# Two rows of a symmetric product multiplied ahead of two others, and four reloads issued ahead of the phase's last four products

## The chip, the cores and the metric

The kernel runs on one core of a Trainium2 chip. The metric is the device time of one execution in microseconds; the number quoted for a kernel is the median of its runs. One further execution is taken with the hardware profiler on, and all rows below come from it. Its engines are named as in the profile: PE is TensorE's matrix work and PEld its weight loads, DVE is VectorE, ACT is ScalarE, POOL is GpSimd, SP is SyncE, which issues nearly all DMAs here. A small q behind an engine means its sequencer.

## The reference

For each of 8 graphs (batches) of 2048 nodes with 64 channels, `adj` is a 2048 x 2048 matrix of f32 (16 MB), and two layers follow one another:

```
Ws = 0.5 * (adj + adj^T);  A = sigmoid(U @ U^T)          # U is 2048 x 16
K  = Ws * A;  d = rsqrt(max(K.sum(-1), 1e-12))
x1 = layernorm(x + w_scale * (d * K * d^T) @ x)           # first layer: K is symmetric
x2 = layernorm(x1 + adj^T @ (x1 @ weight) + bias)         # second layer: adj itself, not K
```

The first layer needs K, the second needs the untouched `adj`.

## The kernel before, in words

A matrix is held in SBUF as 16 row blocks of 128 rows ("row 0" to "row 15"), each 128 partitions x 2048 columns. Rows 6 to 15 have one buffer each, rows 0 to 5 (`EARLY`) have two, for odd and even batches. The columns are in four groups g of four blocks (512 columns).

**Build.** K is symmetric, so only the chunks on and below the diagonal are computed: a chunk (j, g) is row j at column group g with g <= j // 4, as far as the diagonal. `build_chunk` (L481) transposes the blocks of the other rows on PE, `gate_chunk` (L502) computes U @ U^T, ACT takes the sigmoid (L740), DVE adds the transposed part (L856) and multiplies (L867), and writes K over `adj` in the row's buffer. Rows that were built have lost their `adj` where K stands.

**Mix (first layer).** `mix_plan` is a list of steps, written by hand, that PE, ACT, DVE and SP all walk through in its order. PE multiplies z = d * x with K, in two phases: phase 0 yields columns 0 to 7, phase 1 columns 8 to 15. ("rows", phase, [i, ...]) is one product (L564) per row i, two f32 halves of 512 columns, each of which shows as two matmuls in the trace. Where K isn't stored, since it lies above the diagonal, ("turn", ...) transposes it on PE (`turn_k`, L546) and ACT copies it to a tile `kt` or, within the diagonal group, into the row (L764). In phase 0 only rows 0 to 3 use a turned tile, for their second half. ("leave", phase) is ACT's copy of the finished phase out of PSUM (L769), which waits for the last product by `y_ready`. ("chunks", ...) are the first chunks of the next batch's build. ("norm", phase) is the first normalization on DVE (17 instructions in a chain, the last L934), and ("turn_y",) the transposes ahead of it (L603).

**Reloads.** ("free", rows, lo, hi) is SP's step: it waits until the turns and the stored-row products before it in the plan are done (`kt_ready`, `slot_done`), and, from the step "leave" on, for `y_ready`; then it loads the columns lo to hi of these rows of `adj` again (`load_again`, L380), 512 KB for 8 column blocks and 256 KB for 4. A batch has 24 of them: rows 8 to 15 in the midst of phase 0, rows 4 to 7 and then 0 to 3 after phase 0, rows 12 to 15 in phase 1, and rows 8 to 11 after it.

**Window (second layer and next build).** `piece` (L617) multiplies x1 with the reloaded rows, in the order `SPREAD` = 6, 7, 4, 5, 0, 8, 9, ..., 15, 1, 2, 3. When the last piece of a row is done (`row_used`), SP loads the next batch's row into the buffer (`load_next`, L336, 1 MB); the chunks of the next batch are built between the pieces. The first chunk of row j waits for that load (`adj_in`). After the last batch there is no next build, and the second layer runs in three parts (`last_piece`, L697) in the same order of rows, with the second half of the first normalization in between.

SP issues its DMAs in program order on one queue, and each wait holds back all behind it.

Of the kernel before, what the change touches and what calls it, by code (L numbers as in the profile page):

```python
# [67 lines left out]
def diagonal(i):  # L68

    return ("diagonal", i, list(range(i + 1, CHUNK * (i // CHUNK) + CHUNK)))  # L70


def above(g, i):

    return ("above", i, list(range(CHUNK * g, CHUNK * g + CHUNK)))


def mix_plan():

    def diagonals(i):
        return ("turn", [[diagonal(i), diagonal(i + 2)], [diagonal(i + 1), diagonal(i + 5)],
                         [diagonal(i + 4), diagonal(i + 6)]])

    def turn(*units):  # L90
        return ("turn", [[above(g, i)] for g, i in units])

    return [diagonals(0), turn((2, 0), (3, 0), (2, 1)), turn((3, 1), (2, 2), (3, 2)), ("spread_out",),
            ("rows", 0, [8, 9, 10, 11]), ("weight",),
            ("rows", 0, [12, 4]), ("rows", 1, [0, 1, 2]),
            turn((2, 3), (3, 3), (2, 4)), turn((3, 4), (2, 5), (3, 5)), ("chunks", [0, 1]),
            ("rows", 0, [13, 14, 15]), ("rows", 1, [3, 4, 5]),
            turn((2, 6), (3, 6), (2, 7)), turn((3, 7), (1, 0), (1, 1)), ("free", range(8, 16), 0, 8), ("chunks", [2]),
            ("rows", 0, [5]), ("rows", 1, [6, 7]), ("rows", 0, [0, 1]),
            turn((1, 2), (1, 3), (3, 8)), turn((3, 9), (3, 10), (3, 11)), ("chunks", [3]),  # L100
            ("rows", 0, [6, 7, 2, 3]), ("leave", 0),
            ("free", [4, 5, 6, 7], 0, 8), ("free", [0, 1, 2, 3], 0, 4),
            diagonals(8), ("turn_y",), ("norm", 0),
            ("rows", 1, [15, 8, 12, 13, 14]), ("free", [12, 13, 14, 15], 8, 16),
            ("rows", 1, [9, 10, 11]), ("leave", 1), ("norm", 1)]
# [27 lines left out]
def graph_layers(nc, x, adj, u, w_scale, weight, bias, out):  # L133
# [4 lines left out]
    chunks = build_chunks(T)  # L138
    NCH = len(chunks)
    plan_of_mix = mix_plan()  # L140
    entries = [entry for step in plan_of_mix if step[0] == "turn" for entry in step[1]]
    units = [unit for entry in entries for unit in entry]
# [944 lines left out]
```

## Time and profile before

| | us |
|---|---|
| median of 3 runs | 870.47 |
| lowest, highest | 869.03, 870.78 |
| the profiled execution: its time | 872.58 |
| its span, from the first to the last instruction | 870.7 |
| PE busy | 834.6 (96%) |
| DVE, ACT, POOL busy | 569.6, 317.7, 247.6 |
| DMA, adjacency and other loads | 226.65 MB, 71.8% of 16 engines |

The span is 1.9 us shorter than the execution's time, and the median is 2.1 us below it. PE's granted clock was 1.00 (2.4 GHz) nearly throughout; the mean over the span is 0.995. A batch takes some 103 us. Where an engine's idle time is given, the name behind the arrow is what ended it. The rows that the argument rests on stand two sections below.

### The profile page before, as it was taken

The page shows a single profiled execution, that of the slowest core. Times are in us where ns is not written, and L with a number is a line of the kernel's source. Part 1 is how long each engine was busy: PE and PEld are TensorE (multiplying, and loading weights), DVE is VectorE, ACT ScalarE, POOL GpSimd, SP SyncE. Part 2 cuts the span into 40 slices and gives each one's busy share as a digit, 9 for nine tenths or more (in the row PEclk, how much of TensorE's full clock was granted, in tenths as well). Part 3 has the DMA queues.
Part 4 walks back from the last instruction along what each step waited for, and adds up shares of the span by engine and source line. Part 5 has one row for each costly group of instructions (what it writes and reads, how often), then busy time and mean ns, then how long its engine had stood idle before and what let it go on. Part 6 is the DMA issues. An engine that isn't in the chain of part 4 may idle for free.

```text
span 870.7 us, 13615 instructions
## 1 busy us (share of the span) xinstructions
PE 834.6 (96%) x4904; PEld 423.1 (49%) x4904; DVE 569.6 (65%) x1548; ACT 317.7 (36%) x672; POOL 247.6 (28%) x163
## 2 busy tenths in 40 slices
PE   4899999999999999999989999999999999999996
PEld 3454445553455534555335544455445553455533
DVE  4981379646796378863778637875489646896246
ACT  4563233441334423434234332353234441444300
POOL 1520048200580007700256003740048100670000
PEclk9999999999999999999999999999999999999998
DMA  8990988659867698568965689765997759850861
GB/s 335 420 340 16 354 333 287 240 176 369 303 218 290 213 375 281 181 271 274 384 221 192 245 301 373 260 230 173 361 338 258 291 172 371 303 168 2 270 237 24
DMA packets 79841, 227.56 MB, mean 261 GB/s; under 512 B 38688, under 2 KB 38816, under 8 KB 63392
## 3 DMA queue, kind: packets, MB, share of 16 engines
q1 hardware_dynamic: 79328, 226.65, 71.8%
q8 instruction: 39, 0.64, 0.3%
q14 instruction: 26, 0.21, 0.1%
q10 hardware_dynamic: 448, 0.07, 0.0%
HBM read 222.50 MB, written 4.19 MB: 260 GB/s over the span
## 4 chain that ended last, share of the span: by engine, by line
PE 84%; DMA 10%; DVE 3%; SPq 1%; issue 1%; POOL 0%; ACT 0%; DVEq 0%
PE ps_a L564 24%; PE ps_o L617 21%; DMA rows<-in_adj 10%; PE ps_t L546 9%; PE ps_t L481 7%; PE ps_c L546 4%; PE ps_c L481 4%; PE ps_a L502 3%; PE ps_o L697 2%; PE ps_v L502 2%; PE ps_o L628 2%; PE ps_v L603 1%; PE ps_o L481 1%; PE ps_c L522 1%; SPq L336 1%; PE ps_c L510 1%
## 5 line engine op out<-in xcount | busy, mean ns | idle before, releaser
L454 POOL TENSOR_TENSOR shared<-shared,rows 128x1024 f32<-128x1024 f32 (+7 forms) x140 | 226.2, 1616 | 496.7 <-ACT shared L786 444.6
L617 PE MATMUL ps_o<-rows,xs 128*64 128x512 f32 x896 | 215.0, 606 | 1.3 <-issue 0.9
L740 ACT ACTIVATE ps_a<-ps_a 128x512 f32<-128x512 f32 (+2 forms) x188 | 89.4, 518 | 251.0 <-PE ps_a L502 251.0
L564 PE MATMUL ps_a<-rows,shared 128*64 128x512 f32 x640 | 176.4, 600 | 0.0
L856 DVE TENSOR_TENSOR rows<-rows,ps_t 128x512 f32<-128x512 f32 (+3 forms) x195 | 111.5, 608 | 29.3 <-PE ps_t L481 29.3
L481 PEld LDWEIGHTS ps_t<-ident,rows 128*128 128x128 f32 x669 | 73.1, 143 | 85.9 <-issue 57.8
L617 PEld LDWEIGHTS ps_o<-rows,xs 128*64 128x64 f32 x896 | 56.5, 137 | 111.4 <-issue 111.4
L867 DVE SCALAR_TENSOR_TENSOR rows<-rows,ps_a 128x512 f32<-128x512 f32 (+2 forms) x188 | 106.9, 604 | 2.2 <-ACT ps_a L740 0.8
L481 PE MATMUL ps_t<-ident,rows 128*128 128x128 f32 x669 | 98.5, 285 | 9.5 <-DMA rows<-in_adj 4.9
L564 PEld LDWEIGHTS ps_a<-rows,shared 128*64 128x64 f32 x640 | 50.1, 136 | 92.0 <-issue 85.2
L764 ACT COPY shared<-ps_t 128x512 f32<-128x512 f32 x64 | 34.5, 595 | 146.8 <-PE ps_t L546 146.8
L546 PE MATMUL ps_t<-ident,rows 128*128 128x128 f32 x640 | 87.8, 280 | 0.0
L546 PEld LDWEIGHTS ps_t<-ident,rows 128*128 128x128 f32 x640 | 68.3, 140 | 34.9 <-issue 31.1
L564 PE MATMUL ps_a<-kt_more,shared 128*64 128x512 f32 x256 | 82.2, 592 | 0.0
L856 DVE TENSOR_TENSOR rows<-rows,ps_o 128x128 f32<-128x128 f32 (+3 forms) x28 | 13.1, 485 | 93.1 <-PE ps_o L481 93.0
L867 DVE SCALAR_TENSOR_TENSOR rows<-rows,ps_v 128x512 f32<-128x512 f32 (+1 forms) x94 | 59.9, 638 | 11.1 <-ACT ps_v L740 10.2
L481 PE MATMUL ps_c<-ident,rows 128*128 128x128 f32 x349 | 55.7, 278 | 7.9 <-DMA rows<-in_adj 7.7
L856 DVE TENSOR_TENSOR rows<-rows,ps_c 128x512 f32<-128x512 f32 (+1 forms) x88 | 55.7, 633 | 6.0 <-PE ps_c L481 5.9
L925 DVE TENSOR_TENSOR square<-ps_v,d_out 128x512 f32<-128x512 f32 x16 | 11.1, 692 | 70.3 <-PE ps_v L603 70.3
L740 ACT ACTIVATE ps_v<-ps_v 128x512 f32<-128x512 f32 (+1 forms) x94 | 52.2, 555 | 9.6 <-PE ps_v L502 9.5
L502 PE MATMUL ps_a<-u_right,u_left 128*128 128x512 bf16 (+2 forms) x188 | 51.7, 356 | 0.3 <-DVE rows L867 0.2
L546 PE MATMUL ps_c<-ident,rows 128*128 128x128 f32 x320 | 50.1, 279 | 0.0
(126 smaller groups left out, 846.5 us busy)
## 6 DMA issues: line engine op xcount, KB each, us to landing
rows<-in_adj SPq DMA_DIRECT2D x128, 1024.0 KB, 7.0
rows<-in_adj SPq DMA_DIRECT2D x128, 512.0 KB, 7.8
rows<-in_adj SPq DMA_DIRECT2D x64, 256.0 KB, 9.0
xs<-in_x SPq DMA_DIRECT2D x8, 512.0 KB, 6.8
out<-xs SPq DMA_DIRECT2D x7, 512.0 KB, 3.8
out<-xs SPq DMA_DIRECT2D x2, 128.0 KB, 2.1
out<-xs SPq DMA_DIRECT2D x4, 64.0 KB, 1.7
rows<-in_L_gnn_U SPq DMA_DIRECT2D x1, 128.0 KB, 2.2
```

The lines of the kernel that those rows point to most:

```text
L454: pool.tensor_tensor(acc, acc, rows[:, place(j, par), lo * P:hi * P], ALU.add).then_inc(acc_step, 1)
L481: last = pe.transpose(into[:, k * P:(k + 1) * P], rows[:, place(i, par), j * P:(j + 1) * P], ident[:, :])
L502: pe.matmul(gated(b, c), u_left[:, j * P:(j + 1) * P], u_right[:, g * CW:g * CW + w], start=True, stop=True).then_inc(gate_ready, 1)
L546: last = pe.transpose(turn_banks[e % 3][:, lane * P:(lane + 1) * P], rows[:, place(j, par), i * P:(i + 1) * P], ident[:, :])
L564: product = pe.matmul(ps_a[C * half:C * half + C, phase, :], z[:, i], moving, start=first, stop=True, skip_group_check=True)
L617: last = pe.matmul(ps_o[C * q:C * q + C, h, :], xs[:, par, m, :], rows[:, place(m, par), g * CW:(g + 1) * CW], start=(m == spread_order[0] ...
L628: last = pe.matmul(ps_o[:, h, k * P:(k + 1) * P], ut[:, h, k * P:(k + 1) * P], weight2[:, :], start=True, stop=True, skip_group_check=True)
L697: last = pe.matmul(last_banks[n][C * q:C * q + C, 0:(hi - lo) * P], xs[:, 1, m, :], rows[:, place(m, 1), g * CW + lo * P:g * CW + hi * P], ...
L740: act.activation(gated(b, c), gated(b, c), ACT.Sigmoid).then_inc(gate_done, 1)
L764: act.copy(to, turn_banks[e % 3][:, lane:lane + w]).then_inc(kt_done, 1)
L856: dve.tensor_tensor(k, k, banked(turn_banks, b, c), ALU.add).then_inc(sum_done, 1)
L867: dve.scalar_tensor_tensor(k, k, 1.0, gated(b, c), ALU.mult, ALU.mult, accum_out=row_sums[:, j, g:g + 1]).then_inc(k_done, 1)
```

## The change

Phase 0 multiplied rows 4 and 5 earlier and rows 6 and 7 among its last four; this is turned round. The reload of rows 6 and 7 (8 column blocks) and of rows 0 and 1 (4 column blocks) then no longer depends on the last four products, and gets a step of its own ahead of them. What is left of the old step is the reload of 4, 5, 2 and 3.

```diff
-            ("rows", 0, [12, 4]), ("rows", 1, [0, 1, 2]),
+            ("rows", 0, [12, 6]), ("rows", 1, [0, 1, 2]),
...
-            ("rows", 0, [5]), ("rows", 1, [6, 7]), ("rows", 0, [0, 1]),
+            ("rows", 0, [7]), ("rows", 1, [6, 7]), ("rows", 0, [0, 1]),
             turn((1, 2), (1, 3), (3, 8)), turn((3, 9), (3, 10), (3, 11)), ("chunks", [3]),
-            ("rows", 0, [6, 7, 2, 3]), ("leave", 0),
-            ("free", [4, 5, 6, 7], 0, 8), ("free", [0, 1, 2, 3], 0, 4),
+            ("free", [6, 7], 0, 8), ("free", [0, 1], 0, 4),
+            ("rows", 0, [4, 5, 2, 3]), ("leave", 0),
+            ("free", [4, 5], 0, 8), ("free", [2, 3], 0, 4),
```

Lines after it are one higher than before (L380 becomes L381). On SP, the DMAs of one batch from the reload of rows 8 to 15 to that of rows 12 to 15, with what each waits for, before:

```order
L380 DMA rows<-in_adj 128x1024 [waits slot_done,kt_ready]
L380 DMA rows<-in_adj 128x1024 x7
L380 DMA rows<-in_adj 128x1024 [waits y_ready,slot_done,kt_ready]
L380 DMA rows<-in_adj 128x1024 x3
L380 DMA rows<-in_adj 128x512 [waits y_ready,slot_done,kt_ready]
L380 DMA rows<-in_adj 128x512 x3
L380 DMA rows<-in_adj 128x1024 [waits y_ready,slot_done,kt_ready]
L380 DMA rows<-in_adj 128x1024 x3
```

The same place after:

```order
L381 DMA rows<-in_adj 128x1024 [waits slot_done,kt_ready]
L381 DMA rows<-in_adj 128x1024 x7
L381 DMA rows<-in_adj 128x1024 [waits slot_done,kt_ready]
L381 DMA rows<-in_adj 128x1024
L381 DMA rows<-in_adj 128x512 [waits slot_done,kt_ready]
L381 DMA rows<-in_adj 128x512
L381 DMA rows<-in_adj 128x1024 [waits y_ready,slot_done,kt_ready]
L381 DMA rows<-in_adj 128x1024
L381 DMA rows<-in_adj 128x512 [waits y_ready,slot_done,kt_ready]
L381 DMA rows<-in_adj 128x512
L381 DMA rows<-in_adj 128x1024 [waits y_ready,slot_done,kt_ready]
L381 DMA rows<-in_adj 128x1024 x3
```

Two loads of 512 KB and two of 256 KB stand right behind the eight of rows 8 to 15 and wait for `slot_done` and `kt_ready` alone; the other four keep the wait for `y_ready`. The number of DMAs is the same. On PE the instructions stand in the same order with the same shapes. This is the stretch from the last two turns to the turn behind the phase, in both kernels (line numbers of before); the new step waits for the second pair of L546 rows here, and the old one for the last L564 row:

```order
L546 MATMUL ps_t<-ident,rows 128x128 x8
L546 MATMUL ps_c<-ident,rows 128x128 x4
L546 MATMUL ps_t<-ident,rows 128x128 x8
L546 MATMUL ps_c<-ident,rows 128x128 x4
L481 MATMUL ps_o<-ident,rows 128x128 x4
L502 MATMUL ps_o<-u_right,u_left 128x512
L564 MATMUL ps_a<-rows,shared 64x512 x4
L564 MATMUL ps_a<-shared 64x512
L564 MATMUL ps_a<-rows,shared 64x512
L564 MATMUL ps_a<-shared 64x512
L564 MATMUL ps_a<-rows,shared 64x512
```

The first four products' halves (x4) are those of rows 6 and 7 before and of rows 4 and 5 after; nothing else moved on PE.

## Rows read from the trace of the kernel before

**Rows 1.** The page: PE's busy time, and the chain by engine.

```profile
PE 834.6 (96%) x4904; PEld 423.1 (49%) x4904; DVE 569.6 (65%) x1548; ACT 317.7 (36%) x672; POOL 247.6 (28%) x163
...
PE 84%; DMA 10%; DVE 3%; SPq 1%; issue 1%; POOL 0%; ACT 0%; DVEq 0%
```

**Rows 2.** Waits of PE from 60 us on: total us, times, longest.

```profile
PE ps_c L481 <- DMA rows<-in_adj: 7.4, 8, 2.2
PE ps_o L697 <- DMA rows<-in_adj: 1.2, 2, 1.0
```

**Rows 3.** Timeline of PE (start, us, what, idle before): row 8, first and sixth window.

```profile
125.20 0.66 PE L481 MATMUL ps_c<-ident,rows 128*128 128x128 f32 x4 [1.03 <-DMA rows<-in_adj]
...
645.28 0.66 PE L481 MATMUL ps_c<-ident,rows 128*128 128x128 f32 x4 [0.33 <-DMA rows<-in_adj]
```

**Rows 4.** The same: row 9 (second), 11 (fourth), 8 and 9 (fifth window).

```profile
232.93 0.66 PE L481 MATMUL ps_c<-ident,rows 128*128 128x128 f32 x4 [1.53 <-DMA rows<-in_adj]
...
448.62 0.66 PE L481 MATMUL ps_c<-ident,rows 128*128 128x128 f32 x4 [2.19 <-DMA rows<-in_adj]
...
542.09 0.65 PE L481 MATMUL ps_c<-ident,rows 128*128 128x128 f32 x4 [0.64 <-DMA rows<-in_adj]
...
546.41 0.66 PE L481 MATMUL ps_c<-ident,rows 128*128 128x128 f32 x4 [0.45 <-DMA rows<-in_adj]
```

**Rows 5.** Issue and landing of row 9 (fifth), 8, then 11 to 15 (sixth window).

```profile
L336 SPq DMA_DIRECT2D rows<-in_adj x1: 327/327/327, 539.6 to 539.6; - x1
...
DMA to landing us min/median/max: 6.8/6.8/6.8
...
L336 SPq DMA_DIRECT2D rows<-in_adj x1: 328/328/328, 639.6 to 639.6; - x1
...
DMA to landing us min/median/max: 5.6/5.6/5.6
...
L336 SPq DMA_DIRECT2D rows<-in_adj x5: 327/328/328, 651.1 to 666.1; - x5
...
DMA to landing us min/median/max: 4.8/4.8/5.1
```

**Rows 6.** The same, reloads, second window: the eighth; rows 0 to 7; 14 and 15.

```profile
L380 SPq DMA_DIRECT2D rows<-in_adj x1: 428/428/428, 191.9 to 191.9; - x1
...
DMA to landing us min/median/max: 10.9/10.9/10.9
...
L380 SPq DMA_DIRECT2D rows<-in_adj x8: 328/578/1403, 200.0 to 204.0; - x8
...
DMA to landing us min/median/max: 4.2/8.0/8.2
...
L380 SPq DMA_DIRECT2D rows<-in_adj x2: 444/504/565, 207.2 to 207.8; - x2
...
DMA to landing us min/median/max: 8.9/9.2/9.6
```

**Rows 7.** Stretches: engines' busy us, PE's clock, DMA share and GB/s (last).

```profile
198.00:200.50 2.50, 2.50 (x16) 1.09 (x13) 0.00 (x0) 0.51 (x1) 0.00 (x0) 1.00 1.02 411
200.50:203.00 2.50, 2.50 (x18) 1.55 (x18) 1.12 (x2) 1.79 (x7) 0.00 (x0) 1.00 0.83 234
203.00:206.00 3.00, 3.00 (x16) 1.01 (x14) 2.86 (x5) 0.00 (x0) 0.00 (x0) 1.00 0.94 340
```

**Rows 8.** Timeline of PE, the turn of (3, 11), second batch.

```profile
195.02 0.65 PE L546 MATMUL ps_c<-ident,rows 128*128 128x128 f32 x4
```

**Rows 9.** Timeline of the last batch at the start of its second layer.

```profile
828.94 0.69 DVE L934 SCALAR_TENSOR_TENSOR xs<-xs,n_inv 128x512 f32<-128x512 f32 x1
...
829.62 0.58 ACT L769 COPY ut<-ps_a 128x512 f32<-128x512 f32 x1 [6.62 <-PE ps_a L564]
830.56 1.08 PE L697 MATMUL ps_o<-rows,xs 128*64 128x512 f32 x4 [1.02 <-DMA rows<-in_adj]
```

**Rows 10.** A stretch after the wait of 2.19 us: PE's clock is third from the end.

```profile
449.20:452.60 3.40, 3.40 (x10) 0.94 (x10) 2.47 (x7) 1.46 (x3) 1.50 (x1) 0.50 0.03 14
```

## The prediction, made before the changed kernel had run

> **What bounds the kernel now.** I read the page first: TensorE is busy 834.6 us of a span of 870.7, and the chain that ended last runs over PE for 84% and over DMA for 10% [rows 1]. The change removes and adds no matrix work, so only idle time of TensorE can be won or lost. The second view is what TensorE waited for after 60 us, when the startup is over [rows 2]. There are two waits on adjacency loads: 7.4 us in 8 pieces ahead of the transposes of `build_chunk` (L481), and 1.2 us in 2 pieces in the last batch (L697). Nothing else in that view is over 0.9 us. So about 8.6 us depend on transfers. The rest is TensorE at work.
>
> Which loads are late? The timeline shows each wait. Five of the eight at L481 come at the first chunk of row 8 of the next batch, from 1.03 us in the first window (I call the second layer of a batch with the next batch's build a window) to 0.33 in the sixth [rows 3]. The other three are 1.53 (row 9), 2.19 (row 11) and 0.45 (row 9) [rows 4]. Their sum is 4.17, so row 8 has 7.4 - 4.2 = 3.2 us. In the second and seventh window row 8 is late too, by under 0.15 us each, which no row prints.
>
> Why is row 8 late? Its load is issued when TensorE is through with the old row 8 (`row_used`), and TensorE wants the new one 5.3 us later: in the sixth window it is issued at 639.6 and wanted at 645.28 - 0.33 = 644.95, but takes 5.6 [rows 3, 5]. Loads of the same size in the same window that have no reloads ahead of them, rows 11 to 15, have a median of 4.8 [rows 5]. The difference is what is queued ahead: eight reloads of 512 KB, then eight behind `leave`, eight more around the end of phase 1, and new rows 6 and 7.
>
> But it was not full all the time. In the second window the first eight reloads land by 191.9 + 10.9 = 202.8, and the next eight are issued only at 200.0, when phase 0 has left its bank [rows 6]. The first load of an idle stream takes 4.8 us for 1 MB, which at 411 GB/s is 2.5 us of bytes, so some 2 us pass from issue until bytes flow [rows 5, 7]. So from 200.5 to 203 the rate is 234 GB/s, where it was 411 just before, and 340 from 203 to 206 [rows 7]. This is the hole that the change fills.
>
> **The change, part by part.** (1) Rows 6 and 7 trade places with 4 and 5 among the phase 0 products. All four read the same kinds of operands (own columns, no transposed tile) and the same group of z. Same number of matmuls, same shapes, so 0. The copies that row 6 needs come from the first turn, tens of us earlier, so 0.
>
> (2) Reloads of 6, 7, 0, 1 wait for the turn of (3, 11) and for 12 products, not for `y_ready`. The turn ends at 195.02 + 0.65 = 195.7; the old release was at 200.0 [rows 6, 8]. So they are issued 4.3 us earlier (four products and one chunk; in the last batch, which has no chunk, some 0.7 less). They stand behind the first eight, whose bytes flow until about 200.5, and follow without a hole. Rows 6 and 7 also stand first now, where two reloads of 512 KB stood ahead of them. Four reloads (4, 5, 2, 3) keep their old release and find the queue busy. What the stream gains: the eight reloads of rows 0 to 7 take 7.8 us at its full pace (the four of 512 KB that come next, rows 12 to 15, are down at 207.8 + 9.6 = 217.4, 5.2 us after 204.0 + 8.2 = 212.2, so 1.3 each; half for the 256 KB ones; 4 x 1.3 + 4 x 0.65 = 7.8), but took 212.2 - 202.8 = 9.4 [rows 6]. So 1.6 us in this window. The rates say the same: (411 - 234) x 2.5 + (411 - 340) x 3 = 655 KB, 1.6 us at 411.
>
> (3) What of that reaches TensorE? Row 8 was late by at most 1.03 and needs to be at most that much earlier, and a load with nothing ahead takes 4.8 against the 5.3 that TensorE grants it. So the row 8 wait should go whole: -3.2 us. Bounds: 0.1 in each of seven windows if the timed runs have the small kind (-0.7), and -3.2.
>
> (4) In the last batch rows 6 and 7 are the first that the second layer wants. The copy that waits for the last product starts at 829.62, and the first normalization ends at 828.94 + 0.69 = 829.63, but it starts at 830.56 after 1.02 of waiting for row 6 [rows 9], and waits 0.2 more for row 7 [rows 2]. With two reloads fewer ahead of them (2.6 us) and the hole closed (1 us or more) both land over 3 us earlier, far ahead of need. About 0.1 behind the normalization stays, as in the other batches, so -0.9 and -0.2: -1.1 us. All that follows (the transpose of y, the second normalization, the tail) hangs on TensorE here and moves with it.
>
> (5) What is next? Row 9 has 5.7 us: in the fifth window the load is issued at 539.6, and TensorE, had it not waited 0.64 for row 8, would want it at 546.41 - 0.45 - 0.64 = 545.3 [rows 4, 5]. It took 6.8 [rows 5], so it was 1.1 late, of which only 0.45 was waited; the wait for row 8 hid the rest. If such delays stay where they are, 0.6 us come back there, and I allow half as much again for all other windows. If they came from the queue, they go. I take about half: +0.45. VectorE and the PSUM banks come after that. In the seventh window, where row 8 was hardly waited for, TensorE had no wait on a chunk's VectorE work either; in fact none of any window is over 0.15 us, so 0. SP issues the same DMAs, with four waits more for events already past; behind them stand only reloads, so 0.
>
> Sum: -3.2 - 1.1 + 0.45 = -3.85 us. Against the profiled execution (872.58 us, span 870.7) that is 868.7 and 866.9. The median of the runs is 870.47, 2.1 below the profiled one; there it is **866.6**.
>
> **A rule against it.** What the row shows is 411 GB/s in a full stretch [rows 7]. The Trainium skill, HBM Reference, Specifications, gives an effective 358 GB/s per core, though it adds that a core streaming alone measures well above that. By 358 as a ceiling the stretch at 340 would be full, the hole would be worth (358 - 234) x 2.5 / 358 = 0.9 us (an estimate), and the row 8 waits would still mostly go. The trace does not agree with that ceiling here.
>
> **Rivals.** *A, the waits are smaller outside the profile.* The profiled execution is 2.1 us slower than the median, and in two of seven windows row 8 was hardly late. Then (3) gives 0.7, (4) 1.1: 870.5 - 1.8 = 868.7. Against: the timed runs, at 870.5, cannot all be free of waits, and come out 7 us above what the profiled one would be without its long waits (872.6 - 7.4 - 1.7).
>
> *B, the stream does not move.* The hole might be the DMA engines' own (4 KB and 2 KB pieces instead of 8), and an earlier issue would only lengthen the queue: 870.5. Against: the first eight have the same 4 KB pieces and ran at 411.
>
> *C, another wait takes the place.* TensorE arrives some 0.5 us earlier at the chunks, and VectorE, which adds and multiplies each of them, releases the PSUM banks late. Only (4) is left: 869.4. Against: the seventh window.
>
> *D, slower.* Place: the chunks of rows 8 to 11. The wait for row 8 shields the later rows; without it their lateness comes whole and in one piece. After the wait of 2.19 us for row 11 the granted clock fell to half (1.2 GHz) from 449.2 to 452.6, which costs 1.7 us more [rows 10]; after 1.53 it did not fall. Where a wait of 1.5 grows past 2, it costs such a fall. Price per new event 2.2 + 1.7 = 3.9; it decides from two new ones on, since one only eats the gain: 870.5 - 4.3 + 7.8 = 874.0. Against: row 11 was late with nothing queued ahead of it, so such events do not depend on the stream.
>
> **How the numbers follow.** Forecast 0.66, 866.6; A 0.15, 868.7; B 0.06; C 0.06; D 0.07. The low end adds that both row 9 waits (1.53 and 0.45) go: 870.5 - 4.3 - 2.0 = 864.2. The high end is A with a little spread, 868.8. That leaves out B, C, D. A measurement can tell 0.2%, 1.7 us, from no change. The forecast is below 868.7 whole, and A lies on that line, two thirds counted as faster: faster 0.66 + 0.10 = 0.76; same 0.05 + 0.06 + 0.06 = 0.17; slower 0.07.
>
> **What would show it.** In the profile after, two of the reloads of 512 KB and two of 256 KB are issued some 4 us ahead of the other four; the rate in the old hole stays near 400; the eight land about 1.6 us earlier against the first eight; the wait of L481 on loads falls from 7.4 to under 4.5 with no row 8 in it; L697 waits on no load. If the landings come earlier and the row 8 waits stay, step (3) is wrong; if the landings don't, it is B. If the waits go and the time stays, the timed runs never had them.

## The result, and the profile after

The changed kernel took 862.01 us (median of 4 runs, 860.87 to 863.28) beside 869.76 for the kernel before (4 runs): a ratio of 0.9928, with an interval of 0.9904 to 0.9952. The forecast was 866.6 with a range from 864.2 to 868.8. So the sign was right, and the time came out 4.6 us below the forecast and 2.2 below the range. The gain was 7.75 us where 3.85 had been forecast.

The profiled execution has a span of 859.3 us (861.20 us in all), where that of before had 870.7. The page, and what TensorE waited for from 60 us on (total us, times, longest), against [rows 1, 2]:

```profile
PE 830.6 (97%) x4904; PEld 422.9 (49%) x4904; DVE 568.1 (66%) x1548; ACT 317.7 (37%) x672; POOL 247.9 (29%) x163
...
PE 92%; DMA 4%; DVE 1%; SPq 1%; issue 1%; POOL 0%; ACT 0%; DVEq 0%
```

```profile
PE ps_c L482 <- DMA rows<-in_adj: 1.4, 1, 1.4
PE ps_o L618 <- issue: 1.2, 7, 0.2
PE ps_t L708 <- ACT ut L832: 0.5, 1, 0.5
PE ps_o L698 <- issue: 0.2, 1, 0.2
```

Eight waits for loads of 7.4 us became one of 1.4, and the 1.2 us of the last batch are gone. PE's busy time fell by 4.0 us too, though its work is the same: 1.7 us of that is the half clock of [rows 10], and most of the rest can be waits that the profile counts as busy (the next section). What is left at L698 is the 0.18 us behind the normalization (against [rows 9]):

```profile
818.75 0.69 DVE L935 SCALAR_TENSOR_TENSOR xs<-xs,n_inv 128x512 f32<-128x512 f32 x1
819.44 0.59 ACT L770 COPY ut<-ps_a 128x512 f32<-128x512 f32 x1 [6.62 <-PE ps_a L565]
...
819.54 1.51 PE L698 MATMUL ps_o<-rows,xs 128*64 128x512 f32 x6 [0.18 <-issue]
```

The transfers of the second window, as in [rows 6] and [rows 5]: the last two of the first eight reloads, the four that come early, the four that stayed, and the load of row 8. Of each pair of lines the first has the number issued with the first and last start, and the second the time to landing:

```profile
L381 SPq DMA_DIRECT2D rows<-in_adj x2: 524/668/812, 191.0 to 191.6; - x2
...
DMA to landing us min/median/max: 10.3/10.8/11.3
...
L381 SPq DMA_DIRECT2D rows<-in_adj x4: 327/404/434, 195.7 to 197.0; - x4
...
DMA to landing us min/median/max: 8.5/9.5/9.8
...
L381 SPq DMA_DIRECT2D rows<-in_adj x4: 328/459/487, 200.0 to 201.5; - x4
...
DMA to landing us min/median/max: 8.1/9.0/9.1
...
L337 SPq DMA_DIRECT2D rows<-in_adj x1: 328/328/328, 222.1 to 222.1; - x1
...
DMA to landing us min/median/max: 4.8/4.8/4.8
```

The first eight are down at 191.6 + 11.3 = 202.9, and all sixteen at 201.5 + 9.1 = 210.6. So the eight in question took 7.7 us where they took 9.4, and row 8 takes 4.8 us, as a load with nothing ahead of it. It took 5.4 in this window before. The hole in the rate is nearly gone, and a smaller one shows later (compare [rows 7]; GB/s is last):

```profile
198.00:200.50 2.50, 2.50 (x16) 1.10 (x13) 0.00 (x0) 0.52 (x1) 0.00 (x0) 1.00 1.03 413
200.50:203.00 2.50, 2.50 (x18) 1.54 (x18) 1.13 (x2) 1.78 (x7) 0.00 (x0) 1.00 0.99 373
203.00:206.00 3.00, 3.00 (x16) 1.00 (x14) 2.86 (x5) 0.00 (x0) 0.00 (x0) 1.00 1.04 410
208.00:210.00 2.00, 1.82 (x10) 0.53 (x8) 0.86 (x2) 0.59 (x1) 0.00 (x0) 1.00 1.05 352
```

### The profile page after: what moved, and what is told of

The parts are those of the page before. It is cut to its first block, busy times and chain, and to the rows that moved or that the text cites. A ratio compares the mean times of both kernels' runs of the same rounds, so it can differ in the third digit from the quotient of the medians.

```text
span 859.3 us, 13631 instructions
## 1 busy us (share of the span) xinstructions
PE 830.6 (97%) x4904; PEld 422.9 (49%) x4904; DVE 568.1 (66%) x1548; ACT 317.7 (37%) x672; POOL 247.9 (29%) x163
## 4 chain that ended last, share of the span: by engine, by line
PE 92%; DMA 4%; DVE 1%; SPq 1%; issue 1%; POOL 0%; ACT 0%; DVEq 0%
PE ps_a L565 26%; PE ps_o L618 24%; PE ps_t L547 9%; PE ps_t L482 9%; PE ps_c L547 4%; DMA rows<-in_adj 4%; PE ps_c L482 4%; PE ps_a L503 4%; PE ps_o L698 2%; PE ps_v L503 2%; PE ps_o L629 2%; PE ps_v L604 1%; PE ps_o L482 1%; PE ps_c L523 1%; SPq L337 1%; PE ps_c L511 1%
## 5 line engine op out<-in xcount | busy, mean ns | idle before, releaser
L618 PE MATMUL ps_o<-rows,xs 128*64 128x512 f32 x896 | 213.9, 603 | 1.2 <-issue 1.2
L618 PEld LDWEIGHTS ps_o<-rows,xs 128*64 128x64 f32 x896 | 56.2, 136 | 110.3 <-issue 110.3
L857 DVE TENSOR_TENSOR rows<-rows,ps_o 128x128 f32<-128x128 f32 (+3 forms) x28 | 13.1, 485 | 93.1 <-PE ps_o L482 92.9
L868 DVE SCALAR_TENSOR_TENSOR rows<-rows,ps_v 128x512 f32<-128x512 f32 (+1 forms) x94 | 60.0, 638 | 11.2 <-ACT ps_v L741 10.2
L926 DVE TENSOR_TENSOR square<-ps_v,d_out 128x512 f32<-128x512 f32 x16 | 11.1, 692 | 69.0 <-PE ps_v L604 69.0
L503 PE MATMUL ps_a<-u_right,u_left 128*128 128x512 bf16 (+2 forms) x188 | 51.1, 352 | 0.3 <-DVE rows L868 0.2
```

Source lines behind the costliest of these rows:

```text
L503: pe.matmul(gated(b, c), u_left[:, j * P:(j + 1) * P], u_right[:, g * CW:g * CW + w], start=True, stop=True).then_inc(gate_ready, 1)
L618: last = pe.matmul(ps_o[C * q:C * q + C, h, :], xs[:, par, m, :], rows[:, place(m, par), g * CW:(g + 1) * CW], start=(m == spread_order[0] ...
L857: dve.tensor_tensor(k, k, banked(turn_banks, b, c), ALU.add).then_inc(sum_done, 1)
L868: dve.scalar_tensor_tensor(k, k, 1.0, gated(b, c), ALU.mult, ALU.mult, accum_out=row_sums[:, j, g:g + 1]).then_inc(k_done, 1)
```

## A ruler for the waits

A timed run has no trace, and runs of one kernel differ by up to 10.5 us here, so the experiments are read by both: the time, and an account of the profile. Here a window runs on PE from the first matmul of the second layer to the first of the column sums of the next build. TensorE's work in it is the same in every kernel; the two ends are the first L618 (L617 in the kernel before) and the first L523 (L522). In the second window after, in which nothing is waited for, that is 261.54 - 208.99 = 52.55 us:

```profile
208.99 0.65 PE L618 MATMUL ps_o<-rows,xs 128*64 128x512 f32 x2 [0.18 <-issue]
...
261.54 1.07 PE L523 MATMUL ps_c<-shared,ones 128*32 128x512 f32 x8
```

And with one printed wait of 0.51 us, in the sixth window of the kernel with the swap alone (below), it is 673.05 - 619.79 = 53.26:

```profile
619.79 1.51 PE L617 MATMUL ps_o<-rows,xs 128*64 128x512 f32 x6 [0.18 <-issue]
...
638.70 0.66 PE L481 MATMUL ps_c<-ident,rows 128*128 128x128 f32 x4 [0.51 <-DMA rows<-in_adj]
...
673.05 1.07 PE L522 MATMUL ps_c<-shared,ones 128*32 128x512 f32 x8
```

So a printed wait of 0.51 costs 0.71. The same holds of 0.33 (0.55), 1.03 (1.26) and 1.36 (1.57): a wait costs some 0.2 us more than is printed. A likely reason is that the idle time is counted from the end of the matmul before, and that this end is modelled. The table gives for each profile the sum of the seven windows over 7 x 52.54, and the last batch from its column sums to the end over 87.50, the least of any profile. What lies between two windows takes 49.43 to 49.45 us in all of them but the last one of the table, and the start of the program up to the first window differs by at most 0.7, so these two columns hold nearly all of the difference between two spans: for before and after (11.7 + 1.3) - 1.9 = 11.1 of 11.4 us.

| kernel | timed median, us (runs) | before beside it | windows, us over | last batch, us over |
|---|---|---|---|---|
| before | 870.47 (3) | | 11.7 | 1.3 |
| changed | 862.01 (4) | 869.76 | 1.9 | 0.0 |
| changed, three times more | 860.8 (6), 862.9 (8), 862.8 (6) | 867.5, 867.4, 868.0 | 5.7, 1.2, 3.8 | 0.0 |
| swap only | 867.2 (12) | 867.5 | 5.8 | 0.7 |
| order only | 867.8 (12) | 867.5 | 5.6 | 0.4 |
| last batch only | 867.1 (12) | 867.5 | 7.9 | 0.0 |
| all but the last | 861.2 (9) | 867.5 | 0.9 | 0.0 |
| 4 and 5 early, twice | 864.5 (12), 863.6 (12) | 867.5, 867.4 | 5.4, 4.4 | 0.4, 0.3 |
| half the lead | 861.7 (6) | 867.4 | 2.8 | 0.0 |
| wide reload | 869.5 (12) | 867.5 | 10.1 | 0.5 |
| rows 12 to 15 earlier too, twice | 860.3 (6), 860.2 (4) | 867.5, 868.0 | 0.9, 1.4 | 0.0 |
| and rows 4 and 5 | 862.2 (6) | 868.0 | 3.2 | 0.0 |
| later | 889.7 (4) | 867.4 | 14.2, and 11.7 ahead of them | 2.6 |

With a clean window as the ruler, the loss can also be told by place: the first gate matmul (L503, L502 before) behind each row's first chunk is late by what was lost up to there. For the four profiles with the old release in the seven windows, and the four of the changed kernel, in us:

| profile | row 8 | row 9 | all else in the windows | last batch |
|---|---|---|---|---|
| before | 4.9 | 2.6 | 4.3 (row 11 and the half clock 4.1) | 1.3 |
| swap only | 5.2 | 0.0 | 0.6 | 0.7 |
| order only | 4.1 | 1.5 | 0.1 | 0.4 |
| last batch only | 5.9 | 1.2 | 0.8 | 0.0 |
| changed, four times | 1.7, 3.3, 0.7, 2.8 | 0.0, 0.3, 0.2, 0.1 | 0.2, 2.1, 0.3, 0.9 | 0.0 |
| mean, old release and changed | 5.0 and 2.2 | 1.3 and 0.1 | 1.4 and 0.8 | |

The load of row 8 itself took 5.4 to 6.8 us in all 28 windows of the first four, and 4.7 to 5.3 in 22 of the 28 of the changed kernel; in the other six it took 5.7 to 7.3.

## The experiments

Behind each expectation, which was on record before its kernel was built, stands the ratio of the times to the kernel before beside it, with its 95% interval in brackets.

Two theories. *The stream*: all of the gain comes from reloads that stand in the queue before it runs dry, and goes to row 8 of each next batch and to rows 6 and 7 of the last. *Chance*: the long waits of before (rows 9 and 11) are pauses, single loads that land late in any kernel, and what looked like a gain on them is luck.

**The changed kernel again.**

> The changed kernel, run again beside three of its parts. First theory (the stream): all of the gain, 7.75 us, comes from the reloads of rows 6, 7, 0 and 1 standing in the queue before it runs dry, and from nothing in the products; so this one is again 7 to 8.5 us under the kernel before, and in its profile the eight reloads of rows 0 to 7 land within 7.7 to 7.9 us of the eighth reload of rows 8 to 15. Second theory (chance): the waits for rows 9 and 11 in the profile before were pauses of the memory that had nothing to do with the stream; then they are found here too in some window, 1.5 to 2.5 us each, and the gain is 4 to 5 us.

860.8 beside 867.5: 0.9924 (0.9898 to 0.9950). Its eight reloads land in 7.7 to 8.0 us in six of seven windows, but in one in 8.7. And there were three long waits, two at row 8 and one at row 12:

```profile
PE ps_c L482 <- DMA rows<-in_adj: 4.5, 3, 2.0
```

So chance is real: single loads are at times 1 to 2.5 us late, in the changed kernel too. The gain of 6.7 us lies below the 7 to 8.5 of the stream theory and above the 4 to 5 of the other.

**The swap only.** Products as in the change, all reloads in their old place and order.

```diff
-            ("rows", 0, [12, 4]), ("rows", 1, [0, 1, 2]),
+            ("rows", 0, [12, 6]), ("rows", 1, [0, 1, 2]),
...
-            ("rows", 0, [5]), ("rows", 1, [6, 7]), ("rows", 0, [0, 1]),
+            ("rows", 0, [7]), ("rows", 1, [6, 7]), ("rows", 0, [0, 1]),
...
-            ("rows", 0, [6, 7, 2, 3]), ("leave", 0),
+            ("rows", 0, [4, 5, 2, 3]), ("leave", 0),
```

> Only the two rows trade places among the products; all eight reloads keep their old place and order. The stream theory: nothing, within 1 us of the kernel before; row 8 is waited for in most windows as before. A theory in which the order of the products itself matters: a gain of 1 us or more.

0.9989 (0.9973 to 1.0005): no gain that the time can show. This profile is the best picture of the kernel before without long pauses:

```profile
PE ps_c L481 <- DMA rows<-in_adj: 3.8, 8, 0.8
```

Row 8 is waited for in all seven windows, 0.33 to 0.76 us each. They cost 5.2 us in sum, and the windows lose 5.8.

**The order only.** Products as before, eight reloads behind the phase in another order.

```diff
-            ("free", [4, 5, 6, 7], 0, 8), ("free", [0, 1, 2, 3], 0, 4),
+            ("free", [6, 7], 0, 8), ("free", [0, 1], 0, 4), ("free", [4, 5], 0, 8), ("free", [2, 3], 0, 4),
```

> Only the order of the reloads behind the phase: 6, 7, 0, 1, 4, 5, 2, 3 in place of 4, 5, 6, 7, 0 to 3; none is issued earlier. The stream theory: the rows of the next batch are as late as before, but rows 6 and 7 land 2.6 us earlier, so that the wait at the last batch's second layer goes: 1.2 us faster than before. If the hole in the stream did not matter, this kernel would have the whole gain.

1.0009 (0.9989 to 1.0030): the time can't show 1 us. The profile does, against 0.7 of the swap alone and 1.3 of before, with 0.4 left in the last batch; row 8 late in all windows.

**The last batch only.** SP walks through another list where `last` is false:

```diff
+                steps = plan_of_mix
+                if not last:
+                    early = [s for s in steps if s[0] == "free" and s[1] in ([6, 7], [0, 1])]
+                    steps = [s for s in steps if s not in early]
+                    at = [s[0] for s in steps].index("leave") + 1
+                    steps = steps[:at] + early + steps[at:]
-                for step in plan_of_mix:
+                for step in steps:
```

> The changed kernel with the new release of the four reloads in the last batch alone; in the seven batches before it they are issued behind the phase. The stream theory: from the last products to the end 1.3 us less than before (the wait for row 6 and 7), and 52.54 + 0.75 us on average in each window, as before: 1.3 us faster than the kernel before, 4 to 6 slower than the changed one. Second theory (the long waits are pauses that this kernel has no more and no less than the others): the same here, plus one to three waits of 1 to 2.5 us anywhere.

0.9995 (0.9978 to 1.0012), the last batch at its least, the windows at 7.9 us over. The expected gain of 1.3 us is too small for this interval to show or to rule out. Without the early release the windows lost about as much as before.

**All but the last.** The same with `if last:`.

> The complement: the new release in seven batches, the old one in the last. The stream theory: windows at 52.5 us save for pauses, the wait for row 6 back in the last batch: 5 us faster than before, 1.3 us slower than the changed kernel.

0.9926 (0.9900 to 0.9952), 6.3 us, windows at 0.9 us over. The two kernels split the gain: nearly all of it lies in the seven windows. I had expected the wait for row 6 back, and missed: in this list rows 6 and 7 still come first behind the phase, and that alone took the wait away. So in the last batch the order of the reloads can do what the early release does; it did so in full here, and left 0.4 us in the kernel with the order alone.

**Rows 4 and 5 early**, products in the order of before.

```diff
-            ("rows", 0, [6, 7, 2, 3]), ("leave", 0),
-            ("free", [4, 5, 6, 7], 0, 8), ("free", [0, 1, 2, 3], 0, 4),
+            ("free", [4, 5], 0, 8), ("free", [0, 1], 0, 4),
+            ("rows", 0, [6, 7, 2, 3]), ("leave", 0),
+            ("free", [6, 7], 0, 8), ("free", [2, 3], 0, 4),
```

> Products in the order of before; rows 4, 5, 0 and 1 are reloaded ahead of the last four products, 6, 7, 2 and 3 after them. The stream theory: what is loaded doesn't matter, only that the queue has work: as fast as the changed kernel within 1 us, with row 6 landing just in time in the last batch. A theory in which rows 6 and 7 must come first: 1.2 us or more behind the changed kernel.

0.9968 (0.9944 to 0.9991), 3.7 us behind the changed kernel. The stream moved as in that one (7.7 to 7.8 us for eight reloads in six windows), four windows are within 0.4 us of their least, and three had a wait for row 8, the longest 2.5 us. So it was run again beside the changed kernel:

> The changed kernel once more, beside the early reload of 4 and 5 again: 6.5 to 8 us faster than before; clean windows of 52.5 us, and one to three waits at random places that no reload explains.

> Rows 4, 5, 0 and 1 early again. Its first timing was 3.7 us behind the changed kernel, which the stream theory does not explain: its profile has the same stream and clean windows, and 0.4 us more in the tail. If that was the luck of the pauses, it is now within 1.5 us of the changed kernel; if which rows come early matters, it is again 3 us behind.

862.9 and 863.6, both beside 867.4; 0.9942 (0.9920 to 0.9965) and 0.9954 (0.9931 to 0.9978). The changed kernel's gain of 4.5 us is under the 6.5 that I had expected, with only one wait in its profile. The gap between the two shrank to 0.7 us, of which the last batch explains 0.3 to 0.4. Over both times the mean is 864.4 (24 runs), and over all four comparisons that of the changed kernel 862.3 (24 runs). That is 2.1 us with a standard error of 0.6, so it is more than the scatter of runs and more than the last batch. The claim that it doesn't matter which rows come early is therefore not borne out; what makes the difference no run shows.

**Half the lead.** The release stands two products later.

```diff
-            ("free", [6, 7], 0, 8), ("free", [0, 1], 0, 4),
-            ("rows", 0, [4, 5, 2, 3]), ("leave", 0),
+            ("rows", 0, [4, 5]), ("free", [6, 7], 0, 8), ("free", [0, 1], 0, 4),
+            ("rows", 0, [2, 3]), ("leave", 0),
```

> The four reloads are released two products (1.75 us) later than in the changed kernel, so 2.6 us ahead of the old place rather than 4.3. The stream theory: the queue still has bytes for over 2 us at that time, so there is no hole: eight reloads in 7.8 us, as fast as the changed kernel within 1 us. If the gain went with the lead itself, it would be 60% of it, 3 us slower than the changed kernel.

0.9933 (0.9907 to 0.9959), 861.7 beside 867.4 and beside the 862.9 of the changed kernel: the whole gain, not 60% of it. But the expectation of a stream without a hole was missed: the eight took 7.6 to 9.6 us, in four windows 8.4 or more, 8.4 on average. Before they took 9.1 to 10.3. So half of the lead leaves part of the hole open, and it was enough even so. Row 8 had lost under 1 us in 25 of the 28 windows with the old release, and the 1.2 us that the stream won on average would cover that.

**A wide reload.** Rows 6 and 7 are reloaded in all 16 column blocks, 1 MB more a batch that nothing needs.

```diff
-            ("free", [6, 7], 0, 8), ("free", [0, 1], 0, 4),
+            ("free", [6, 7], 0, 16), ("free", [0, 1], 0, 4),
```

> The changed kernel, but the early reload of rows 6 and 7 takes all 16 column blocks, 1 MB more in each batch, which nothing needs: 2.5 us more of stream, against the 1.6 that the change wins. The stream theory: row 8 lands about 0.5 to 1 us later than before, so that each window takes 53.8 to 54.5 us (before 53.3) with a wait for row 8 in every one: 3 to 7 us slower than the kernel before. If the queue's length were of no account for row 8 (the second theory alone), it would be as fast as the changed kernel.

1.0020 (1.0003 to 1.0037), 869.5 beside 867.5: slower, and less so than expected. All eight reloads now take 10.2 to 10.4 us in every window, without a hole, and row 8 is waited for in each:

```profile
PE ps_c L482 <- DMA rows<-in_adj: 5.7, 9, 1.2
PE ps_t L482 <- DMA rows<-in_adj: 1.3, 2, 0.8
```

Four windows are at 53.36 to 53.40 us, 0.86 over the least. The load of row 8 took 5.9 us in these four and 6.2 to 7.1 in the others. The early issue is the same as in the changed kernel; what is new is the 1 MB more in the queue, and with it the gain was gone and 2 us more. That is the stream theory's best witness, and chance alone can't make it.

**Later.** The kernel before with its eight reloads behind the first product of phase 1. Its first wait comes ahead of the ruler's first matmul, so the table gives that part by itself.

```diff
-            ("free", [4, 5, 6, 7], 0, 8), ("free", [0, 1, 2, 3], 0, 4),
-            diagonals(8), ("turn_y",), ("norm", 0),
-            ("rows", 1, [15, 8, 12, 13, 14]), ("free", [12, 13, 14, 15], 8, 16),
+            diagonals(8), ("turn_y",), ("norm", 0),
+            ("rows", 1, [15]), ("free", [4, 5, 6, 7], 0, 8), ("free", [0, 1, 2, 3], 0, 4),
+            ("rows", 1, [8, 12, 13, 14]), ("free", [12, 13, 14, 15], 8, 16),
```

> The kernel before with the eight reloads of rows 0 to 7 released 3 us later, behind the turns and the first product of phase 1. The stream theory: the hole grows by 3 us, row 6 lands 2 to 2.5 us after it is wanted at the start of every window, and row 8 is later than before by what is left: 2.5 to 3.5 us in each of eight batches, 20 to 28 us slower. Where a wait of over 2 us lets the granted clock fall (rival D), 1.7 us more in each such batch, up to 40 us slower.

889.7 beside 867.4: 1.0263 (1.0222 to 1.0304), 22 us, within what was expected. Its waits, and two stretches around one wait of 2.06 us that ended at 318.4 (the clock stands third from the end):

```profile
PE ps_o L617 <- DMA rows<-in_adj: 13.1, 7, 2.1
PE ps_c L481 <- DMA rows<-in_adj: 5.8, 8, 1.4
```

```profile
316.00:319.30 3.30, 1.24 (x6) 0.40 (x6) 0.45 (x1) 0.58 (x1) 0.00 (x0) 1.00 0.99 348
319.40:322.70 3.30, 3.30 (x12) 1.21 (x10) 0.26 (x1) 0.00 (x0) 0.00 (x0) 0.50 1.03 401
```

Seven waits at the window's first product have 13.1 us in sum and none over 2.1, and one of them was followed by half the clock, 3.4 us of it. The eighth, at the last batch, was the longest, and the clock stayed at 1.00:

```profile
845.75 1.08 PE L697 MATMUL ps_o<-rows,xs 128*64 128x512 f32 x4 [2.40 <-DMA rows<-in_adj]
```

```profile
845.70:849.10 3.40, 3.15 (x14) 1.07 (x16) 0.30 (x1) 0.00 (x0) 0.00 (x0) 1.00 1.05 408
```

**The next hole.** In phase 1 rows 12 to 14 come ahead of row 8, so that their reload is issued one product earlier.

```diff
-            ("rows", 1, [15, 8, 12, 13, 14]), ("free", [12, 13, 14, 15], 8, 16),
-            ("rows", 1, [9, 10, 11]), ("leave", 1), ("norm", 1)]
+            ("rows", 1, [15, 12, 13, 14]), ("free", [12, 13, 14, 15], 8, 16),
+            ("rows", 1, [8, 9, 10, 11]), ("leave", 1), ("norm", 1)]
```

> The changed kernel, and in phase 1 rows 12, 13 and 14 come ahead of row 8, so that the reload of rows 12 to 15 is issued one product (0.9 us) earlier, where the changed kernel's stream has its next, smaller hole. The stream theory: the hole goes, rows 6 to 8 of the next batch land 0.5 to 0.9 us earlier, but row 8 has no wait left to lose: as fast as the changed kernel or up to 1.5 us faster, by what the earlier stream takes off the pauses near row 8.

0.9915 (0.9894 to 0.9937), 7.2 us. To tell it from the changed kernel, it was run beside that one:

> The changed kernel beside two that close the next hole, for a comparison on one chip: 5 to 7 us faster than before; windows of 52.5 us save for single waits at a row that was late by chance.

> The kernel with rows 12 to 14 ahead of row 8 in phase 1 again. If the smaller hole ahead of the reload of rows 12 to 15 still costs something (a pause anywhere in the stream then meets less reserve at row 8), it is 0.5 to 1.5 us faster than the changed kernel beside it; if the stream no longer matters once row 8 has nothing ahead of it, it is the same within 0.5 us.

> The same, and rows 4 and 5 are reloaded before the last two products of phase 0, 1.75 us ahead of their place in the changed kernel. The stream has no hole there, so the stream theory says: nothing more than the kernel without it, within 0.5 us.

The changed kernel 862.8 (0.9932, 0.9914 to 0.9951), this one 860.2 (0.9913, 0.9897 to 0.9929), the one with rows 4 and 5 earlier as well 862.2 (0.9930, 0.9914 to 0.9946). The runs of the second lie from 860.0 to 860.6, those of the changed one from 860.2 to 863.4. The intervals overlap, and the kernel that has the same reload of rows 12 to 15 and more is no faster, so a gain of 1 to 2 us over the changed kernel is not shown. Its medians, 860.3 and 860.2, are the lowest of all versions.

## Why the prediction was right or wrong, point by point

**What bounds the kernel: right.** TensorE's work did not change (the swap alone moved nothing), and the waits on loads, with the half clock behind one of them, are what went: 11.1 of the 11.4 us between the two profiles.

**(1) and (2), the stream: right.** 7.8 us were worked out for the eight reloads; they took 7.7 to 7.9 in all seven windows after (8.3 in the last batch). The release came at 195.7, as read.

**(3), the row 8 wait, 3.2 us: the mechanism right, the number right by two errors that cancel.** The systematic wait goes, as row 8 lands after 4.8 us in a clean window. But the term took the printed idle time for the cost, and a window "under 0.15" for nothing. Row 8 cost 4.9 us in the profile before, not 3.2: each wait costs some 0.2 us more than is printed, and the seventh window, which has no other wait, lost 0.3 (52.84). And it did not go whole: row 8 is still waited for in 6 of the 28 windows of the changed kernel's four profiles, and cost 1.7 us in the first of them. That leaves 3.2, and 5.01 - 2.15 = 2.9 on average over four profiles each.

**(4), the last batch, 1.1 us: right.** It was 1.27 in the two profiles, (48.64 + 40.14) - (47.80 + 39.71), where each pair is the time from the column sums to the first L697 and from there to the end. With the swap alone only 0.7 was left to win. The reason given, early release and order together, had more than it needed: in one experiment the order alone did it, in the other it left 0.4 us.

**(5), +0.45 us for row 9: the step that failed.** It said that the wait for row 8 hides lateness of row 9, which comes back when that wait goes. The runs show the opposite sign: row 9 cost 2.6 us in the profile before and 0.0 in the one after, and 1.3 and 0.1 on average over four profiles each. It is waited for in five of the 28 windows with the old release, for 4.0 us in sum, and in none of the 28 of the changed kernel. So the term should have been about -1.2 instead of +0.45. How much of that the stream does is open: three other kernels with an early release met one wait for row 9 each (0.59, 1.74 and 1.97 us), and over all eleven profiles with the early release in the windows row 9 cost 0.6 us on average.

**The rest of the sum: a term at nothing.** The wait of 2.19 us for row 11 and the half clock behind it [rows 4, 10], 4.1 us in all, were left out of the sum, since the change does not reach them. That reason stands, but such pauses are luck, and luck need not strike twice: the profile after had none of them. On average over the four profiles each, all places but rows 8 and 9 give 0.6 us more.

**The base, and luck.** The first comparison, four runs each, has a gain of 7.75 us. Three further ones have 6.7, 4.5 and 5.2, and the kernel with all but the last batch 6.3. All runs together have medians of 867.6 (89 runs of before) and 862.6 (24 of the changed one), 4.9 us apart, and means 5.7 apart. The account by place gives about the same: 7.75 - 3.13 = 4.6 us in the windows and 0.7 to 1.3 in the last batch. So the terms, 3.85, were 1 to 2 us too small, which the sign of (5) explains. The larger part of the 4.6 us between forecast and result is the base: the forecast started from 870.47, the median of three runs, where 89 runs have 867.6. That all four runs of before in the first comparison lay at 869.0 or more, as only 24 of the other 85 do, is more than plain luck would often give; what made them slow is open.

**The rivals.** *A* (the waits are smaller outside the profile) fell: the gain was larger than the 1.8 us that it allows in each of the four comparisons. *B* (the stream does not move) fell to the landings: 7.7 us where it was 9.4. *C* (another wait takes the place) fell: no window after has a printed wait on VectorE, and four of them are at 52.54 to 52.55 us. *D* (late rows merge and let the clock fall) fell for this change. Its price is as told, 3.4 us at half the clock, but its condition, a wait that grows past 2 us, is not what decides: with the later release seven waits at the window's start, 1.9 us on average, saw the clock fall once, and after that kernel's wait of 2.40 us and the one of 2.48 us for row 8 (rows 4 and 5 early) it stayed at 1.00.

**The rule against it.** With 413 and 410 GB/s before and behind the old hole the trace does not show the share of 358 GB/s (the Trainium skill, HBM Reference, Specifications) as a ceiling for this core, and the change filled the hole up to 373. It agrees with what the same section adds, that a core streaming alone measures well above it.

## What to carry to other kernels

Where transfers run late at one point, look up the queue for a hole in the rate, not only at the late one: a release some microseconds earlier for anything that is already free fills it. It only has to win as much as the late load is late: here 2.6 us of lead gave as much as 4.3, and 1 MB more in the queue took it all back. Price a wait by the distance of two fixed instructions around it, in a stretch with the wait and one without, not by the idle time printed. Look up what a second profile of the same kernel says before a single long wait is used for or against a term. And take the base for a forecast of 0.5% from more than three runs.

## What the runs showed of the hardware

Of the 595 loads of 1 MB for rows 11 to 15 in the 17 profiles, which have no reloads ahead of them, 580 took 4.6 to 5.7 us from issue to landing (median 4.8) and 15 took 5.8 to 7.5. Such late loads, at rows 8 to 10 too, bring waits of up to 2.5 us at up to three places of an execution of the changed kernel and its variants. Between the four profiles of the changed kernel, with spans of 858.4 to 863.1 us, the windows' waits make up 4.5 of the 4.6 us.

After waits of 2.06 and 2.19 us the granted clock fell to half (1.2 GHz) for 3.4 us. After waits of 1.94, 2.40 and 2.48 us it did not, so the length of the wait alone doesn't tell.
